# Attention scores from six part products in 96 rows, and the product with v in pairs of key blocks

### What does this kernel compute?

```python
# first layer: an expert's feed-forward block and a layer norm
h = gelu(x @ Wi[e] + bi[e]); o = h @ Wo[e] + bo[e]
x = layernorm(o + x) * gamma[e] + beta[e]
# second layer: adaptive norm, attention with bias and mask, feed-forward
x = ln(x) * (1 + scale) + shift
q, k, v = (heads(x @ W + b) for W, b in ((Wq, bq), (Wk, bk), (Wv, bv)))
scores = einsum('bhqd,bhkd->bhqk', q / sqrt(16), k) + attention_bias   # 8 x 16 x 512 x 512
scores = where(mask, -inf, scores)
ctx = einsum('bhqk,bhkd->bhqd', softmax(scores), v)
x = x + (ctx @ Wo + bo)
out = x + gelu2((ln(x) * g2 + beta2) @ W1 + b1) @ W2 + b2
```

### Which lines change?

The products of parts (1, 2) and (2, 1) are left out: six remain, q parts in the rows' order 0, 0, 0, 1, 2, 1 against k parts 1, 2, 0, 0, 0, 1. The score matmul then goes over 96 rows, `t_qs`, `t_ks` have 96 partitions and `sc_qk` six copies instead of eight. The product with v is made for key blocks 0 and 1 one behind the other, 4 tiles after the group's sixteenth tile is through, and for blocks 2 and 3 at 12 tiles; before, they stood at 0, 4, 8 and 12. The last block stays where it was.

```diff
-TERMS = [(0, 0), (0, 1), (0, 2), (1, 0), (1, 1), (1, 2), (2, 0), (2, 1)]
-NP3 = len(TERMS)
+Q_AT = (slice(0, 3), slice(3, 6, 2), slice(4, 5))
+K_AT = (slice(2, 5), slice(0, 6, 5), slice(1, 2))
+NP3 = 6
 KR = HD * NP3
...
-                g = slice(a, NP3, 3) if n else slice(3 * a, min(3 * a + 3, NP3))
+                g = (K_AT if n else Q_AT)[a]
                 k = len(range(NP3)[g])
                 load(d_p[b % 2][n], sc_qk[b, n, mt, g].rearrange("i p s -> p i s"), parts[b % 2][n][:, a:a + 1, mt, :].broadcast_to([128, k, S]))
...
-                for kk in range(NT):
-                    m = n - LAG - CLAG - PSTEP * kk
+                for pair in range(2):
+                    m = n - LAG - CLAG - PSTEP * (2 * pair + 1)
                     if 0 <= m < N and m % 16 == 15:
-                        context(m // 16, kk)
+                        context(m // 16, 2 * pair)
+                        context(m // 16, 2 * pair + 1)
```

### What did one profiled run look like?

The page is one execution under the profiler, slowest core; times in us unless marked ns, Lnnn a source line. Parts: engine busy times, 40 slices in busy tenths (PEclk is TensorE's granted clock), DMA queues, the critical chain, the costliest instruction groups (busy, mean ns, idle before and its releaser), DMA issues.

```text
span 1008.3 us, 19654 instructions
## 1 busy us (share of the span) xinstructions
PE 984.2 (98%) x6746; PEld 735.4 (73%) x6746; DVE 840.8 (83%) x1984; ACT 749.6 (74%) x1234; POOL 690.6 (68%) x365
## 2 busy tenths in 40 slices
PE   8999999999899999999999999999999899999998
PEld 7879988999565565656656565656666699999898
DVE  6699999997968999999999999999999655555653
ACT  7754576546689999999999999999999544444444
POOL 2666766764257988989989899998988744444210
PEclk9999999999999999999999999999999999999999
DMA  8748778879999999999999999999999522221001
GB/s 276 273 132 295 259 253 302 311 249 332 368 300 406 387 390 377 384 390 360 392 367 362 370 354 395 374 352 365 348 354 272 140 86 67 75 75 42 22 22 42
DMA packets 141412, 275.26 MB, mean 273 GB/s; under 512 B 19954, under 2 KB 76018, under 8 KB 141186
## 3 DMA queue, kind: packets, MB, share of 16 engines
q1 hardware_dynamic: 140882, 273.93, 76.9%
q10 hardware_dynamic: 432, 0.07, 0.0%
HBM read 222.03 MB, written 51.92 MB: 272 GB/s over the span
## 4 chain that ended last, share of the span: by engine, by line
PE 85%; DVE 5%; ACT 4%; DMA 4%; issue 1%; SPq 1%; POOL 0%; DVEq 0%; ACTq 0%; POOLq 0%
PE psT L734 20%; PE psH L618 17%; PE psO L618 16%; PE psV L747 11%; PE psS L723 11%; PE psQ L618 4%; DMA t_ks<-sc_qk 3%; PE psS L721 2%; PE psA L618 2%; DVE t_y L1104 1%; ACT t_chf L1021 1%; ACT t_cTh L846 1%; SPq L280 1%; PE psX L771 1%; DMA t_wi_f<-in_L_cond_Wi 1%
## 5 line engine op out<-in xcount | busy, mean ns | idle before, releaser
L1507 POOL TENSOR_TENSOR t_bt<-t_bt,t_mb 128x1024 f32<-128x1024 f32 x198 | 418.7, 2149 | 49.7 <-DMA t_bt<-in_fside_Bx16xSxS 49.4
L1288 DVE CUSTOM_DVE_ANT_0 t_bt<-psS,t_bt 128x512 f32<-128x512 f32 x512 | 338.1, 686 | 30.5 <-PE psS L723 29.3
L956 ACT ACTIVATE t_bt<-t_bt,t_nm 128x512 f32<-128x512 f32 x512 | 346.0, 721 | 4.5 <-DVE t_nm L1288 4.5
L734 PE MATMUL psT<-t_idf,t_bt 128*128 128x128 f32 x2048 | 308.9, 273 | 1.1 <-ACT t_bt L956 0.9
L734 PEld LDWEIGHTS psT<-t_idf,t_bt 128*128 128x128 f32 x2048 | 249.8, 141 | 67.5 <-ACT t_bt L956 19.2
L723 PE MATMUL psS<-t_ks,t_qs 128*128 128x512 bf16 x512 | 195.1, 381 | 4.4 <-DMA t_ks<-sc_qk 4.2
L846 ACT ACTIVATE t_pt<-psT 128x512 f32<-128x512 f32 x268 | 159.6, 596 | 25.0 <-PE psT L734 24.4
L1298 DVE COPY t_pt<-psT 128x512 f32<-128x512 f32 x244 | 167.3, 686 | 2.6 <-PE psT L734 2.6
L747 PE MATMUL psV<-t_pt,t_vs 128*17 128x512 f32 x1024 | 134.2, 598 | 0.0
L723 PEld LDWEIGHTS psS<-t_ks,t_qs 128*128 128x128 bf16 x512 | 49.9, 98 | 91.3 <-DVE t_nm L1288 83.4
L883 ACT ACTIVATE psH<-psH,t_bi 128x512 f32<-128x512 f32 x64 | 42.4, 662 | 71.6 <-PE psH L618 68.4
(11 more groups left out here) (185 smaller groups left out, 1951.3 us busy)
## 6 DMA issues: line engine op xcount, KB each, us to landing
t_bt<-in_fside_Bx16xSxS SPq DMA_DIRECT2D x256, 512.0 KB, 7.3
sc_qk<-t_parts SPq DMA_DIRECT2D x64, 384.0 KB, 6.6
t_qs<-sc_qk SPq DMA_DIRECT2D x64, 256.0 KB, 6.0
t_ks<-sc_qk SPq DMA_DIRECT2D x64, 256.0 KB, 7.1
t_wo_f<-in_L_cond_Wo SPq DMA_DIRECT2D x8, 1024.0 KB, 6.0
sc_qk<-t_parts SPq DMA_DIRECT2D x32, 256.0 KB, 8.0
t_wi_f<-in_L_cond_Wi SPq DMA_DIRECT2D x7, 1024.0 KB, 8.3
sc_v<-t_v SPq DMA_DIRECT2D x8, 544.0 KB, 8.4
```

The costliest lines, as they stand in the source:

```text
L734: ins = e.transpose(psT[turned_bank(n)][:, kk, :], bt[u % NB][:, t, kk * 128:(kk + 1) * 128], idf[:, :])
L956: e.activation(p, p, ACT.Exp, bias=nm[:, n % NR:n % NR + 1], scale=-1.0).then_inc(a_exp, 1)
L1288: e.tensor_tensor_reduce(bt[u % NB][:, t, :], s, bt[u % NB][:, t, :], -1.0, 3.0e38, ALU.add, ALU.min, nm[:, n % NR:n % NR + 1]).then_inc(v ...
L1507: e.tensor_tensor(bt[u % NB][:, hs, :], bt[u % NB][:, hs, :], mb[b % 2][:, hs, :], ALU.add).then_inc(g_M, 1)
```

### How fast was the old version?

| what | value |
| --- | --- |
| median of three runs | 1008.79 us |
| span of the profiled execution | 1008.3 us |
| TensorE (PE) busy | 984.2 us, 98% |
| VectorE (DVE) busy | 840.8 us, 83% |
| ScalarE (ACT) busy | 749.6 us, 74% |
| GpSimd (POOL) busy | 690.6 us, 68% |
| DMA, all | 275.26 MB, mean 273 GB/s |
| DMA, 500 to 700 us | 368 GB/s, busy share 1.00 |
| PE matmul psS<-t_ks,t_qs (L723) | x512, mean 381 ns |
| PE matmul psV<-t_pt,t_vs (L747) | x1024, mean 598 ns |
| PE matmul psT<-t_idf,t_bt (L734) | x2048, mean 273 ns |

### What did the forecast say?

In attention, from about 300 to 745 us, TensorE was taken to set the pace with VectorE close behind. From 1008.8 us: unmasked stretches -3, masked pairs -5, traffic -2, burst +2, giving 1001 us, range 992 to 1009.

### What happened to the run time?

Change in run time: +4.5%.

The changed kernel takes 1052.26 us (median of five runs, 1050.91 to 1063.21) against 1008.74 us of the kernel before beside it (1007.95 to 1010.57): ratio 1.045, 95% interval 1.041 to 1.050. Slower by 43.5 us, outside the range.

What follows compares the result with a forecast made beforehand.

Steps and rivals of the forecast that it cites:

- fewer bytes taken as a gain of 2 us: Attention's q and k copies: a quarter less traffic each way, about 8.4 MB each, saves 2 of TensorE's 3.0 us `t_ks` waits.
- 2 us for the burst: Pairs in attention: a 1.9 us TensorE burst, with three score banks in VectorE's hand, was charged 2 us.
- The rival that the prediction named: At 64 pairs, emptied score banks cost VectorE and ScalarE 0.25 us beyond the gain; about 1015 us; slower by over 0.2%: 0.11.
- A score matmul over 96 rows: Attention's score products: one over 96 rows should stream as long as one over 128, column counts being unchanged.
- 0.2 was forecast: Product with v: each of 64 pairs saves TensorE 0.17 us idle at entry and perhaps 0.03 on the way out.
- The first stage didn't move: First stage: bound by TensorE, it was forecast to hardly move.
- the 8 us that these savings were to bring: Pairs in attention: unmasked stretches give 3 us, limited by VectorE's 3.66; about 24 pairs with a masked head give 5 us.

### Why was the prediction wrong?

**The main cause is the 96-row loads of q and k parts.** With the product with v as before and six products in 96 rows, the kernel took 1056.83 us against 1008.95, and with the loads and matmuls over 96 rows alone, eight copies still stored, 1063.65 against 1010.73. The whole change took 1052.26. Put the other way round: taking the pairs out of the change gives nothing back, and going back to 128 rows while keeping the pairs gives 1033.12 us, 19 of the 43.5 us. In each kernel with 96 rows the DMA engines stayed busy all through attention (share 0.99 to 1.01), while the rate fell from 372 GB/s to between 320 and 328.

**The step that failed first: fewer bytes taken as a gain of 2 us.** The prediction took a quarter off the copies, and with it 2 us off TensorE's 3.0 us of waits for `t_ks`. Bytes did fall, to 136.13 MB for 389 tiles between 330 and 745 us (0.350 MB a tile) from 154.53 MB for 422 (0.366), by 4%, but the rate fell by 12%. The waits for `t_ks` rose from 3.0 to 10.2 us with the whole change, and to 28.4 us with 96 rows and no pairs. There they come once for each group of 32 tiles, when the group's q and k are not yet in. That kernel did 382 tiles in the 415 us instead of 422, which is 39 us more for its 382. The waits explain 25 of them. The clock, 0.97 on average instead of 1.00, explains at most 12 more (an estimate, 0.03 x 415). The page of before shows a busy share of 1.00 beside 368 GB/s, with no room for slower transfers; it was read as traffic to be relieved, and the shape of the transfers was not looked at.

**How 96 rows slow the transfers.** Packets of 2048 bytes took 92 ns on average before and 116 to 119 ns with 96 rows; those of the bias, whose loads were not changed, went from 171 to between 193 and 194 ns. Nothing points to engines left idle for want of rows: 16 or more packets were under way in 89% of the stretch with the change, against 82% before. The same 128 rows loaded in halves of 64, with no byte more or less but in packets of 4096 bytes, gave 276 GB/s and 1174.58 us. So the shape of a load, and not its bytes, is what counts; that it is the set of rows is the likeliest reading, as 96 rows with packets of 2048 bytes are slow as well. The Trainium skill, "SBUF — State Buffer", section "Door 1: The DMA port swizzle", states that the DMA side of SBUF has 16 ports with 8 partitions each, chosen by bits of the partition number, and that rows 0 to 63 reach only 8 of them. If all 16 engines share a load of 64 rows, two of them then meet at each port; packets of 4096 bytes at 235 ns instead of 171 fit that. In "DMA: Bandwidth & Descriptors" of the Trainium skill, section "The descriptor swizzle", it is stated that in a 128-partition transfer each engine writes one port. By both together, 16 engines that took six rows each of 96 would meet at ports, in loads and against the bias. That is an inference: the trace doesn't show which engine wrote where, and the cause below the level of rows stays open.

**The second step that failed: 2 us for the burst.** The prediction took VectorE to have three score tiles in hand whenever TensorE spends 1.84 us on a pair of blocks. Pairs alone, on 128 rows, took 1033.12 us against 1008.95. In the timelines looked at, VectorE has one or two maxima and one copy left when a pair begins, and then stands still for 0.5 to 1.1 us. The transposes just ahead wait for ScalarE's exponentials (16.7 us of such waits on TensorE's matmuls between 330 and 745 us) and hold up the scores behind them. With the transposes five tiles behind the scores instead of four, the paired kernel took 1010.34 us, like the kernel before beside it (1010.73); that wait fell to 1.5 us, and VectorE's for scores from 38.4 to 13.5 us. What the later transposes would do without pairs was not tried. The rival that the prediction named, a burst that VectorE doesn't make up for at 1015 us, was the right mechanism for the pairs and too small by 18 us. Its sum also took TensorE's gain off a second time: a loss of 0.25 us "more than is gained" at 64 pairs is 16 us, and with the 2 us of traffic that gives 1023.

**The terms that held, and the gain that did not come.** A score matmul over 96 rows takes as long as one over 128 (383 and 381 ns). TensorE does save 0.23 us on a pair where 0.2 was forecast, though the parts were not as forecast: 0.17 us is idle time of the weight loads, which is partly hidden, and by the starts of TensorE's instructions 0.09 us is saved at the entry and 0.14 us behind it. The first stage didn't move: TensorE was busy 193.6 us of the first 200, as against 193.5. But the 8 us that these savings were to bring did not come even where nothing stood against them: in the paired kernel with later transposes TensorE's busy time between 330 and 745 us fell from 411.6 to 405.1 us, VectorE's stayed at 395 to 396, and the time was that of the kernel before.

**Why the two costs don't add.** 96 rows alone cost 48 us, pairs alone 24, both 43.5. A likely reading, not tested by itself: time in which TensorE waits for exponentials at a pair is time in which q and k catch up. TensorE's waits are 14.7 us for exponentials and 10.2 us for `t_ks` with both, none and 28.4 us with 96 rows alone, 16.7 and 0.7 us with pairs alone. The intervals of the whole change and of 96 rows alone (1.041 to 1.050 and 1.041 to 1.052) do not tell them apart.

### What carries over to other kernels?

Where the DMA engines are busy all the time, the rate can depend on which partitions each load covers: fewer rows can cost more than their bytes bring, so keep such loads on all 128 partitions or measure the rate in GB/s beside the busy share. The busy share alone doesn't tell: it was 0.98 to 1.01 at 276 GB/s and at 372. Ahead of joining work into bursts on an engine, count what its consumers really have in hand at that moment in the timeline, and not how many buffers they have; what holds the burst's engine up just before it may be another wait, and here one tile more of distance removed it.

### What was not expected of the hardware?

- Loads of 64 rows in the place of loads of 128 rows are much dearer than their bytes: the same bytes in as many loads, 276 instead of 372 GB/s, 1174.58 us instead of 1010.73.
- A shape that is bad for one transfer goes with slower packets of others: the bias packets' mean rose from 171 to 193 ns and the start of their slowest tenth from 166 to 271 ns, though their loads were the same.
- Late loads cost again by TensorE's clock. In the changed kernel TensorE stood idle 1.97 us for `t_ks` at 412 us; a pair behind it, in a stretch with a granted clock of 0.69 on average, so partly at the level of 1.2 GHz, took 3.10 us instead of 1.91:

```profile
413.79 0.38 PE L724 MATMUL psS<-t_ks,t_qs 96*128 96x512 bf16 x1 [1.97 <-DMA t_ks<-sc_qk]
...
415.63 3.10 PE L748 MATMUL psV<-t_pt,t_vs 128*17 128x512 f32 x16
```

Over 330 to 745 us the granted clock was 0.99 with the change, 0.97 with 96 rows alone and 0.89 with loads of 64 rows, against 1.00 before. It falls where the waits for `t_ks` grow (10.2, 28.4 and 84.2 us against 3.0), so it is a further cost of the late loads and not a cause of its own.
